# Experts: ranks and marks of the experts not chosen, on GpSimd instead of VectorE

### Which function is being tuned?

```python
x = x + 0.5 * _L1_ffn_ref(_layernorm(x, axis=-1), ...)

def _L1_ffn_ref(x, router_w, router_b, expert_w, expert_b):
    logits = jnp.einsum('bsd,ed->bse', x, router_w) + router_b
    probs = jax.nn.softmax(logits, axis=-1)
    weights = jnp.max(probs, axis=-1)
    top1 = jnp.argmax(probs, axis=-1)
    y_all = jnp.einsum('bsd,eod->bseo', x, expert_w) + expert_b
    y = jnp.take_along_axis(y_all, top1[:, :, None, None], axis=2)[:, :, 0, :]
    return y * weights[:, :, None]
```

### What was edited?

For the batches that are routed inside the loop, from the third on (`b` from 1 on, in each of the two uses), the comparison and the multiplication that give the rank, and the marks, are instructions of GpSimd; VectorE keeps the maximum of the ranks between them. One instruction on VectorE (compare and multiply) becomes two on GpSimd. The first batches of each use stay wholly on VectorE. The mark is now the difference of the largest rank and the rank (0 to 8) and not a comparison (0 or 1), and the scale with which ScalarE copies it is a quarter of the one before. On GpSimd the low half of x (`x_lower`) now stands before the addition of the batch before (`add`), between the ranks and the marks.

```diff
--- before.py
+++ after.py
@@ -27,7 +27,7 @@
 W_UP = 2.0 ** 6
 W_DOWN = 1.0 / W_UP
 
-E_OUT = 2.0 ** 14
+E_OUT = 2.0 ** 12
 E_PUSH = 2.0 ** 16 - 2.0 ** 12
 E_GROUP = 32
 M_UP = 2.0 ** 12
@@ -335,9 +335,15 @@
             "e_logits_in_psum", "e_logits_shifted", "e_exp", "e_sum_inverse", "e_prob_ready", "e_not_chosen",
             "e_not_chosen_transposed", "e_not_chosen_rows")]
         s_erows_in, s_erows, s_ebias = sem("e_rows_loaded"), sem("e_rows_set"), sem("e_bias_rows_placed")
+        s_etop, s_erank, s_efirst = sem("e_at_top"), sem("e_ranked"), sem("e_first_found")
         s_estep = sem("e_routing_step")
         s_groot = sem("g_root_step")
-        E_STEPS = 4
+        E_STEPS = 2
+
+        def mark_others(engine):
+            rank = e_rank.rearrange("p (q o e) -> p q o e", q=SUB, o=1).to_broadcast([P, SUB, P // E_GROUP, E])
+            first = e_first.rearrange("p (q o c) -> p q o c", q=SUB, o=1).to_broadcast([P, SUB, P // E_GROUP, E])
+            return engine.tensor_tensor(e_not.rearrange("p (q o c) -> p q o c", q=SUB, c=E_GROUP)[:, :, :, 0:E], first, rank, ALU.subtract)
 
         def expert_banks(t):
 
@@ -704,6 +710,18 @@
                     pool.wait_ge(s_ez, t0 + SUB * (b + 1) + SUB)
                     pool.tensor_tensor(seq(x_tok, b), seq(x_tok, b), e_z[b % 2], ALU.add).then_inc(s_eadd, SUB)
 
+                def rank(b):
+                    pool.wait_ge(s_esh, b + 1)
+                    pool.wait_ge(s_efirst, b)
+                    pool.tensor_scalar(e_rank, e_shift, 0.0, None, ALU.is_ge).then_inc(s_etop, 1)
+                    pool.wait_ge(s_etop, b // NB * (NB - 2) + b % NB - 1)
+                    pool.tensor_tensor(e_rank, e_rank, con_("rev_index"), ALU.mult).then_inc(s_erank, 1)
+
+                def not_chosen(b):
+                    pool.wait_ge(s_efirst, b + 1)
+                    pool.wait_ge(s_eoutp, b)
+                    mark_others(pool).then_inc(s_enot, 1)
+
                 if use == 0:
                     begin(pool, ph["i"])
                     pool.memset(q_parts[:, 3 * S:4 * S], 0.0).then_inc(s_mset, 1)
@@ -720,10 +738,14 @@
                     norm(2)
                     x_lower(n0 + LEAD)
                 for b in range(NB):
+                    if b and b + 1 < NB:
+                        rank(use * NB + b + 1)
+                    if b and b + 2 < last:
+                        x_lower(n0 + SUB * (b + 2))
+                    if b and b + 1 < NB:
+                        not_chosen(use * NB + b + 1)
                     if b:
                         add(b - 1)
-                        if b + 2 < last:
-                            x_lower(n0 + SUB * (b + 2))
                     if b + 3 < last:
                         prep_rstd(n0 + SUB * (b + 3))
                         norm(b + 3)
@@ -1645,22 +1667,25 @@
                     step(b, 1)
                     dve.tensor_tensor(by(e_shift, SUB), by(bank(7, 0, SUB * E), SUB), over(e_max, SUB, E), ALU.subtract).then_inc(s_esh, 1)
 
+                def first_of(b):
+
+                    dve.wait_ge(s_erank, b + 1)
+                    dve.wait_ge(s_enot, b)
+                    dve.tensor_reduce(e_first, by(e_rank, SUB), AX_X, ALU.max).then_inc(s_efirst, 1)
+
                 def select(b):
 
                     dve.wait_ge(s_esh, b + 1)
-                    dve.scalar_tensor_tensor(e_rank, e_shift, 0.0, con_("rev_index"), ALU.is_ge, ALU.mult).then_inc(s_estep, 1)
-                    step(b, 2)
-                    dve.tensor_reduce(e_first, by(e_rank, SUB), AX_X, ALU.max).then_inc(s_estep, 1)
-                    step(b, 3)
+                    dve.scalar_tensor_tensor(e_rank, e_shift, 0.0, con_("rev_index"), ALU.is_ge, ALU.mult).then_inc(s_erank, 1)
+                    first_of(b)
+                    dve.wait_ge(s_efirst, b + 1)
                     dve.wait_ge(s_eoutp, b)
-                    rank = e_rank.rearrange("p (q o e) -> p q o e", q=SUB, o=1).to_broadcast([P, SUB, P // E_GROUP, E])
-                    first = e_first.rearrange("p (q o c) -> p q o c", q=SUB, o=1).to_broadcast([P, SUB, P // E_GROUP, E])
-                    dve.tensor_tensor(e_not.rearrange("p (q o c) -> p q o c", q=SUB, c=E_GROUP)[:, :, :, 0:E], rank, first, ALU.not_equal).then_inc(s_enot, 1)
+                    mark_others(dve).then_inc(s_enot, 1)
 
                 def invert_sum(b):
                     dve.wait_ge(s_eexp, b + 1)
                     dve.tensor_reduce(e_sum, by(e_exp, SUB), AX_X, ALU.add).then_inc(s_estep, 1)
-                    step(b, 4)
+                    step(b, 2)
                     dve.wait_ge(s_eprob, b)
                     dve.reciprocal(e_rec, e_sum).then_inc(s_erec, 1)
 
@@ -1722,8 +1747,10 @@
                             prep_bn(n0 + SUB * (b + 3), SUB * ((b + 3) % NB))
                         if k == 0 and more:
                             route(b0 + b + 1)
-                        if k == 1 and more:
-                            select(b0 + b + 1)
+                        if k == 1 and more and b == 0:
+                            select(b0 + 1)
+                        if k == 1 and more and b:
+                            first_of(b0 + b + 1)
                         if k == 0 and not more and ph["next"] == ("M",):
                             attention(plan[ph["i"] + 1], 1, False)
                         if k == 2 and b + 3 < last:
```

### Where does the old version spend its time?

One profiled execution on the slowest core, in us unless ns is written; L12 is line 12 of the kernel. 1 busy time (PEld: TensorE's weight loads), 2 busy tenths in 40 slices (PEclk: granted clock), 3 DMA queues, 4 the chain that ended last, 5 costly groups with the idle time before them and its releaser, 6 DMA issues. The chain is left out here.

```text
span 1578.4 us, 43650 instructions
## 1 busy us (share of the span) xinstructions
PE 1527.0 (97%) x15760; PEld 909.5 (58%) x15760; DVE 1263.8 (80%) x2662; ACT 935.6 (59%) x1826; POOL 882.1 (56%) x902
## 2 busy tenths in 40 slices
PE   7999999999999999899999999999999899999998
PEld 4666666666666567566666666666653334444443
DVE  7976777777887799787776777778779789999968
ACT  6755555555655444455555555556653378888843
POOL 2865756657664255565765756657446334444454
PEclk9999999999999999999999999999999899999999
DMA  4300000000001143200000000000001112112012
GB/s 164 106 10 5 7 0 7 7 0 7 5 4 35 37 94 75 42 9 1 9 3 3 7 0 7 7 1 8 6 12 34 41 43 55 36 42 49 23 35 67
DMA packets 74637, 43.41 MB, mean 28 GB/s; under 512 B 54106, under 2 KB 71162, under 8 KB 74372
## 3 DMA queue, kind: packets, MB, share of 16 engines
q1 hardware_dynamic: 74500, 41.60, 10.7%
HBM read 10.47 MB, written 2.10 MB: 8 GB/s over the span
## 5 line engine op out<-in xcount | busy, mean ns | idle before, releaser
L648 POOL TENSOR_TENSOR scratch<-scratch 128x512 f16<-128x512 f32 x379 | 441.5, 1166 | 381.7 <-ACT scratch L868 381.3
L1438 DVE SCALAR_TENSOR_TENSOR scratch<-psum,scratch 128x512 f32<-128x512 f32 x512 | 352.7, 689 | 234.9 <-PE psum L2026 212.5
L863 ACT ACTIVATE scratch<-psum 128x512 f32<-128x512 f32 x512 | 305.2, 597 | 394.2 <-PE psum L2026 393.3
L2068 PE MATMUL psum<-ffn_down_hi,scratch 128*128 128x128 f16 x2048 | 369.3, 219 | 0.3
L2070 PE MATMUL psum<-ffn_down_hi,scratch 128*128 128x128 f16 x2048 | 369.3, 219 | 0.0
L2069 PE MATMUL psum<-ffn_down_lo,scratch 128*128 128x128 f16 x2048 | 369.3, 219 | 0.0
L868 ACT ACTIVATE scratch<-scratch 128x512 f16<-128x512 f32 x512 | 318.6, 622 | 12.6 <-DVE scratch L1438 12.4
L2068 PEld LDWEIGHTS psum<-ffn_down_hi,scratch 128*128 128x128 f16 x2048 | 200.3, 98 | 59.1 <-POOL scratch L648 0.7
L2069 PEld LDWEIGHTS psum<-ffn_down_lo,scratch 128*128 128x128 f16 x2048 | 200.4, 98 | 57.9
L2070 PEld LDWEIGHTS psum<-ffn_down_hi,scratch 128*128 128x128 f16 x2048 | 200.4, 98 | 0.0
L2024 PE MATMUL psum<-x_hi,ffn_up_hi 128*128 (+1 forms) x512 | 194.1, 379 | 2.0 <-DVE scratch L1438 2.0
(11 more groups left out here) (235 smaller groups left out, 2612.7 us busy)
## 6 DMA issues: line engine op xcount, KB each, us to landing
scratch<-scratch SPq DMA_DIRECT2D x96, 128.0 KB, 2.7
raw<-in_ffn_w_dram SPq DMA_DIRECT2D x8, 768.0 KB, 4.3
ffn_up_hi<-scratch SPq DMA_DIRECT2D x32, 128.0 KB, 2.8
x_tok<-in_x_dram SPq DMA_DIRECT2D x8, 256.0 KB, 7.1
out_dram<-x_tok SPq DMA_DIRECT2D x7, 256.0 KB, 2.3
raw<-in_lin_dram SPq DMA_DIRECT2D x1, 1092.0 KB
x_hi<-scratch SPq DMA_TRANSPOSE x46, 2.3
x_lo<-scratch SPq DMA_TRANSPOSE x46, 2.3
```

Of the source, the lines that this page charges most:

```text
L648: pool.tensor_tensor(h_lo[r], h32[r], h_hi[r], ALU.subtract).then_inc(s_plo, 1)
L863: act.activation(gate_act[k % 2], bank(k % 2), ACT.Silu, scale=W_DOWN).then_inc(s_s, 1)
L1438: dve.scalar_tensor_tensor(h32[k % HSLOTS], bank(5 + k % 2), W_DOWN, gate_act[k % 2], ALU.mult, ALU.mult).then_inc(s_h, 1)
L2068: pe.matmul(dst, h_hi[r][:, cols], hi, start=k % FC == 0 and n == 0, stop=False, skip_group_check=True)
```

### How long did it take before?

| | |
|---|---|
| time, median of 3 runs | 1579.33 us (1576.07 to 1581.68) |
| profiled execution, its own time | 1580.1 us |
| its span | 1578.4 us |
| busy share PE, DVE, ACT, POOL | 97%, 80%, 59%, 56% |
| chain that ended last, `pick_expert` (DVE L1673) | 3% |
| granted clock of TensorE, mean | 0.993 |
| POOL root of a batch (L618) | 1014 ns |
| POOL normed x of a batch (L699, four of 452 ns) | 1.81 us |
| POOL low half of x (L622) | 1159 ns |
| POOL addition of the weighted expert (L705) | 1271 ns |

### Faster or slower?

The kernel needs nearly the same time, 0.38% less.

The changed kernel takes 1573.6 us (median of 7 runs, 1572.38 to 1577.59) where the kernel before, in the runs beside it, takes 1581.37 us: ratio 0.9962, interval 0.9953 to 0.9971. A later comparison gave 1575.07 us against 1579.83 us, ratio 0.9966, interval 0.9954 to 0.9978. The ratios aren't the quotients of the medians, which would be 0.9951 and 0.9970; the means of the first comparison, 1574.02 and 1579.98 us, give 0.9962. So the change makes the kernel faster by 0.3 to 0.4%, some 5 to 6 us.

What follows compares the result with a forecast made beforehand. VectorE was taken to set the pace in both Experts stages, with TensorE close behind limiting the saving to 0.5 to 0.6 us a batch; 11 times 0.55 is 6 us, giving 1573 us, range 1568.5 to 1578.5 us.

Steps and rivals of the forecast that it cites:

- VectorE sets the pace, and about 0.9 us of it can go: Both Experts stages: VectorE runs almost without a gap; moving rank and marks off it would alone save about 0.9 us a batch.
- TensorE does not allow all of that, 0.5 to 0.6 us a batch: Experts batch: TensorE's product can come only 0.47 to about 0.6 us earlier, so 0.5 to 0.6 us a batch is saved.
- the cost of the rank: VectorE in an Experts batch: the rank was taken to cost 0.57 us, which the change removes.
- the next batch's first maximum to wait for the bias product: End of an Experts batch: VectorE's next first maximum waits for TensorE's expert bias at 1201.05, moving as much as the product.
- 11 batches times 0.55 us is 6 us: Both Experts stages: 12 of 16 batches change, the last two saving less, so 11 times 0.55 gives 6 us.
- GpSimd's three instructions: GpSimd in Experts: two products of 0.25 us each and marks of 0.45 us, about 1 us; 6.2 us fits into 7.1.
- The marks come just in time: Experts batch: marks, behind x's low half, ready around 1198.7 when TensorE asks; tight, may cost a tenth or two.
- GpSimd's queue as the bound: Rival in Experts: VectorE and TensorE wait on GpSimd; 1 us a batch net loss gives 1586 us; slower by over 0.3%: 0.08.

### Why was the prediction right in the time, and where its steps were off?

**The main cause.** Taking ranks and marks off VectorE shortened VectorE's path in a batch of Experts by 0.94 us; 0.60 us of it came back, because VectorE's small negation of the mean then ran beside GpSimd's addition and was held until it ended; so a full batch takes 7.30 us instead of 7.65 us. In the traces that is about 3.7 us of the 5 to 6 us gained; 1.3 to 1.6 us more go with TensorE's granted clock at the end of the first Experts, and the cause of that stays open. That the moved work and not GpSimd's new order brings the gain was shown by giving the kernel before nothing but the new order on GpSimd: 8.17 us a batch and a ratio of 1.0031 to the kernel before. With the marks alone put back on VectorE the batch took 7.46 us and the ratio was 0.9988.

**The time: right, in part by luck.** 1573 us was forecast, with 1568.5 to 1578.5 us as the range; 1573.6 and, later, 1575.07 us were measured, ratios 0.9962 and 0.9966. The forecast took 6 us off; about 3.7 us came from VectorE's shorter path, and a clock effect that the forecast did not have made up most of the rest.

**VectorE sets the pace, and about 0.9 us of it can go: right.** The third maximum of a batch follows the second by 1.22 us instead of 2.16 us.

**"TensorE does not allow all of that, 0.5 to 0.6 us a batch": wrong in the agent, and too high.** The saving is 0.35 us, and VectorE still ends the waits: TensorE waits 0.37 us and 0.20 us for it in each batch. What was overlooked is that a VectorE instruction can be held until GpSimd's instruction beside it ends. The trace of the kernel before showed it already: the rank took 0.57 us, from 1197.34 to 1197.91, while GpSimd's low half of x ran to 1197.86, and the same instruction took 0.18 us where GpSimd was idle. GpSimd's low half beside the first and VectorE's row of the second, in the kernel before:

```profile
1196.71 1.15 POOL L622 TENSOR_TENSOR scratch<-x_norm,scratch 128x512 f16<-128x512 f32 x1
```

```profile
1566.42 0.18 DVE L1651 SCALAR_TENSOR_TENSOR scratch<-scratch,con_sb 128x32 f32<-128x32 f32 x1
```

The prediction took 0.57 us as the cost of the rank. About 0.4 us of it was a wait for GpSimd. In the changed kernel such a wait sits on another instruction: the negation of four numbers per partition takes 0.77 us, where it took 0.17 us before, and ends at 1200.05, GpSimd's addition at 1200.03. With the addition put back ahead of the ranks, and nothing else changed, the negation took 0.17 us and the batch 6.99 us. There VectorE does wait for TensorE's bias product, 0.19 us a batch, and the saving is 0.66 us, a little above the 0.5 to 0.6 us that the prediction set as TensorE's limit; TensorE still waits 0.33 us for VectorE in such a batch. The Trainium skill, SBUF — State Buffer, "Who interferes with whom", gives as the cause a pair of SBUF ports that VectorE and GpSimd share: a VectorE instruction in a two-port mode, which `tensor_scalar` can enter, and a GpSimd instruction block each other for a whole instruction, so does one with two operands in SBUF beside a GpSimd instruction that reads SBUF, and `tensor_reduce` on trn2 never does. The traces agree: beside the held rank and negation, the reduction of the ranks took 0.17 us in the middle of GpSimd's low half of x (1197.28 to 1198.44).

The prediction also took the next batch's first maximum to wait for the bias product at 1201.05. In the kernel before it did not: it started at 1201.50, 0.10 us after the start of VectorE's reciprocal and with no idle time before it.

```profile
1201.40 0.18 DVE L1665 RECIPROCAL scratch<-scratch 128x4 f32<-128x4 f32 x1
```

**"11 batches times 0.55 us is 6 us": right sum by luck, wrong parts.** In the traces the five intervals from the second to the seventh batch of the first Experts give 7.53 + 7.65 + 7.64 + 7.66 + 7.65 - (7.32 + 7.30 + 7.30 + 7.30 + 7.32) = 1.6 us. The second Experts gives 1.8 us (52.19 to 50.38 us, from the low half of attention's last output to the last maximum). The last two batches of the first Experts give 1.65 to 1.95 us (17.35 and 17.06 us in two traces of the kernel before, 15.40 and 15.41 us in two of the changed one). Together 5.1 to 5.4 us. Of the last part 0.35 us is the saving of a full batch, in the seventh. The other 1.3 to 1.6 us were not in the prediction: they go with TensorE's granted clock, which between 1230 and 1240 us was down to 0.71 and 0.75 (a mean of stretches at 2.4 and at 1.2 GHz) in the two traces of the kernel before and 1.00 in both of the changed kernel. TensorE's longest wait for VectorE about there was 2.2 us in the kernel before and 1.8 us in the changed one, but that does not decide it: with the kernel before's work on VectorE and GpSimd's order alone changed, the wait was 2.4 us and the clock 1.00. Over the timed runs the mean clock was 0.9926 (21 runs before) and 0.9943 (6 runs after). That the change itself keeps the clock up isn't shown: the changed kernel with GpSimd's addition put first left TensorE less idle in the first Experts and ran at a mean of 0.9914. This part stays open.

**GpSimd's three instructions, "about 1 us" with 0.25, 0.25 and 0.45 us each: right.** 0.31, 0.24 and 0.40 us. (The four that it had before add up to 5.26 us by the means of the kernel before and not to 5.2; the conclusion is the same.)

**The marks come just in time: right in the middle of a stage, not at its start.** In full batches TensorE did not wait for them. In the second batch of the second Experts, the first in which GpSimd works ranks, they came late, and VectorE waited 0.69 us for them; with the addition ahead of the ranks 1.91 us, which with a longer sixth batch used up what that order gained in the stage. That is the way to a slower kernel that the prediction named, GpSimd's queue as the bound, at one batch in each case and not at twelve.

### What carries over to other kernels?

An instruction's time in a trace can be another engine's: before a VectorE instruction is costed, compare its end with the end of the GpSimd instruction beside it, and take its shortest instance as its own cost. When work moves to GpSimd, list what VectorE does while each GpSimd instruction will then run, since a small VectorE instruction in that time may be held to its end: here the rank and the marks (two operands in SBUF) and the `tensor_scalar` of the mean were, the reductions not. And judge a reorder by the whole stage and by timed runs: 0.31 us a batch was gained here and the time stayed where it was, lost in two batches of the second Experts and beside a lower clock.

### What did the runs show that I had not expected?

- A VectorE instruction of 4 elements per partition takes 0.16 to 0.17 us alone, 0.77 us behind the rest of a GpSimd addition of 1.27 us, and 1.27 us when both start together: `ln_var` in the second batch of the second Experts of the changed kernel ran from 1524.70 to 1525.97, the addition from 1524.68 to 1525.95.

The row of VectorE in the changed kernel, and then GpSimd's:

```profile
1524.70 1.27 DVE L1376 TENSOR_SCALAR ln_var<-ln_mv 128x4 f32<-128x4 f32 x1
```

```profile
1524.68 1.27 POOL L711 TENSOR_TENSOR x_tok<-x_tok,scratch 128x512 f32<-128x512 f32 x1
```

- GpSimd's side shows little of it: its addition takes 1.27 us with a held VectorE instruction beside it and 1.27 us without one.
- The stretch after the first Experts, up to the first low half of attention's output, took 65.65 and 68.40 us in two traces of the same kernel: with the granted clock (0.91 and 0.86) it moves by half the size of the whole effect. One trace of each kernel would have given the change 2.8 us that aren't its own.
